# Two transformer layers: score maxima by groups of four heads, an operand tile of its own for the second half, modulation and weight splits at other places of the order

## The edit

- The maxima are sent on by groups of four heads (8 s1 tiles) and not by pairs (4 tiles). They are transposed unsplit; ACT then takes the high part from PSUM and DVE the low part. AHEAD falls from 16 to 14, s1 has three PSUM banks (it had two, and now shares them with the maxima), s2 two (it had three).
- In layer 0 the adaLN rows of the second norm and both gates are one step, among the first s1 steps; a gate is then one matmul of a row of ones with a finished row, and not three with the weights. The adaLN steps of layer 1 come at 12 to 31.
- The second half's modulated and split activations go into the tile `hpost`, and not into the first half's `hpre`; their norm, modulation and products are interleaved with those of the first half (`heads_steps`). The layer norm's statistics are taken tile by tile.
- The split of the weights' tails goes from DVE to POOL, all but the first one. In layer 1 POOL's weight splits wait until the first s1 tile is reduced.
- After attention, two of the five fc1 units of the first half, the second half's projection, the splits of the first half's hidden tile and parts of fc2 are interleaved.

```diff
-AHEAD = 16
+AHEAD = 14
 BLOCKS = NS // GROUP
-MX_RING = 4
+MX_RING = 2
...
-ADA_ROWS = ((0, 1), (3,), (4,))
-ADA_GATE = (None, 2, 5)
+ADA_PARTS = (((0, 1), (2, 3, 4, 5)), ((0, 1), (2, 3), (4, 5)))
+SEL_BY_ACT = ((1, 0, 1, 0, 1, 1, 0, 1), (1, 0, 1, 0, 1, 1, 0, 1))
...
+    steps = [("ada_c",), ("ada_load", 0, 0), ("w_load", 0, W_QKV0), ("w_load", 0, W_QKV1), ("x_load",), ("w_load", 0, W_QKV_TAIL),
+             ("ada_load", 0, 1), ("ada_load", 0, 2), ("b2_load",)]
+    steps += [("stats", 0, 0, 0), ("stats", 0, 0, 1), ("aggr", 0, 0, 0), ("sel_set",), ("ln", 0, 0, 0), ("tr", 0, 0, 0),
+              ("w_split", 0, W_QKV0), ("w_split", 0, W_QKV1), ("w_split", 0, W_QKV_TAIL)]
+    steps += [("stats", 0, 0, 2), ("stats", 0, 0, 3), ("aggr", 0, 0, 1), ("q_zero",), ("ada_row", 0, 0), ("ada_t", 0, 0),
+              ("ln", 0, 0, 1), ("mod", 0, 0, 0), ("split", 0, 0, 0)]
+    steps += [("w_load", 0, c) for c in FIRST_LOADS]
+    steps += heads_steps(0)
...
+def heads_steps(layer):
+    steps = [("qk", layer, 0, 2), ("tr", 0, layer, 1), ("qk_out", layer, 0, 2), ("qk", layer, 0, 0), ("mod", 0, layer, 1)]
+    steps += sel_steps(layer, 0, 2) + [("qk_out", layer, 0, 0), ("split", 0, layer, 1), ("qk", layer, 0, 1)]
+    steps += sel_steps(layer, 0, 0) + [("qk_out", layer, 0, 1), ("v", layer, 0), ("v_out", layer, 0)]
+    steps += [("qk", layer, 1, 2)] + sel_steps(layer, 0, 1) + [("qk_out", layer, 1, 2), ("v", layer, 1), ("v_out", layer, 1)]
+    return steps + sel_steps(layer, 1, 2)
...
+    at = [(-10, ("qk", layer, 1, 1)), (-9, ("qk_out", layer, 1, 1)), (-7, ("sel", layer, 1, 4)),
+          (-4, ("v", layer, 2)), (-3, ("v_out", layer, 2)), (-2, ("v", layer, 3)), (-1, ("v_out", layer, 3)),
+          (1, ("qk", layer, 1, 0)), (2, ("qk_out", layer, 1, 0))]
...
+    steps = []
+    for u in range(EARLY_FC1, PAIRS):
+        steps += [("fc1", layer, 0, u), ("fc1_out", layer, 0, u)]
+    steps += [("tro", layer, 1), ("tro_hi", layer, 1), ("tro_lo", layer, 1), ("gelu", layer, 0)]
+    steps += [("proj", layer, 2), ("hsplit", layer, 0, 0), ("proj", layer, 3), ("hsplit", layer, 0, 1), ("x1", layer, 2),
+              ("stats", 1, layer, 2), ("x1", layer, 3), ("stats", 1, layer, 3), ("aggr", 1, layer, 1), ("hsplit", layer, 0, 2)]
+    steps += fc2(0, 0, 1, 2) + [("ln", 1, layer, 1)] + fc2(1, 0) + [("tr", 1, layer, 1)] + fc2(1, 1, 2)
+    steps += [("mod", 1, layer, 1), ("split", 1, layer, 1)]
...
-            if s % PER_PAIR == PER_PAIR - 1:
-                m = s // PER_PAIR
-                for off, kind in zip((2, 3, 5, 5), ("mx_hi", "mx_lo", "mx", "mx_out")):
-                    at[t + off].append((kind, layer, m))
+            if s % PER_GROUP == PER_GROUP - 1:
+                for off, kind in zip((2, 2, 3, 3), ("mx", "mx_hi", "mx_lo", "mx_out")):
+                    at[t + off].append((kind, layer, s // PER_GROUP))
...
+WEIGHTS_AT = (
+    [(-8, ("w_split", 0, W_PROJ)), (-7, ("w_split", 0, W_PROJ_TAIL)), (-3, ("w_load", 0, W_FC1_1)), (-2, ("w_split", 0, W_FC1_0)),
+     (4, ("w_split", 0, W_FC1_1)), (5, ("w_load", 0, W_FC1_TAIL)), (5, ("w_load", 0, W_FC2_0)),
+     (8, ("w_split", 0, W_FC1_TAIL)), (12, ("w_split", 0, W_FC2_0)), (13, ("w_load", 0, W_FC2_1)), (13, ("w_load", 0, W_FC2_2)),
+     (20, ("w_split", 0, W_FC2_1)), (21, ("w_load", 1, W_QKV0)), (26, ("w_split", 0, W_FC2_2)),
+     (29, ("w_load", 1, W_QKV1)), (29, ("w_load", 1, W_QKV_TAIL)), (34, ("w_split", 1, W_QKV0)), (37, ("w_load", 1, W_PROJ)),
+     (38, ("w_split", 1, W_QKV1)), (41, ("w_split", 1, W_QKV_TAIL)), (45, ("w_load", 1, W_PROJ_TAIL)), (45, ("w_load", 1, W_FC1_0))],
+    [(-9, ("w_split", 1, W_PROJ)), (-8, ("w_split", 1, W_PROJ_TAIL)), (-7, ("w_split", 1, W_FC1_0)),
+     (-3, ("w_load", 1, W_FC1_1)), (-3, ("w_load", 1, W_FC1_TAIL)), (-2, ("w_split", 1, W_FC1_1)), (0, ("w_split", 1, W_FC1_TAIL)),
+     (5, ("w_load", 1, W_FC2_0)), (5, ("w_load", 1, W_FC2_1)), (8, ("w_split", 1, W_FC2_0)), (13, ("w_load", 1, W_FC2_2)),
+     (16, ("w_split", 1, W_FC2_1)), (24, ("w_split", 1, W_FC2_2))])
...
+EARLY_FC1 = 3
+ADA_AT = (
+    [(-14, ("ada_row", 0, 1)), (-13, ("ada_t", 0, 1)), (-12, ("ada_gate", 0, 2)), (-11, ("ada_gate", 0, 5)),
+     (-11, ("b2_gate", 0)), (-10, ("ada_load", 1, 0)), (12, ("ada_row", 1, 0)), (13, ("ada_t", 1, 0)), (13, ("ada_load", 1, 1)),
+     (20, ("ada_row", 1, 1)), (21, ("ada_gate", 1, 2)), (22, ("ada_t", 1, 1)), (21, ("ada_load", 1, 2)), (28, ("ada_row", 1, 2)),
+     (29, ("ada_gate", 1, 5)), (30, ("ada_t", 1, 2)), (31, ("b2_gate", 1))],
+    [])
...
-S1_BANKS, S2_BANKS, PV_BANK, LIN_BANKS = (0, 1), (2,3, 4), 5, (6, 7)
+S1_BANKS, S2_BANKS, PV_BANK, LIN_BANKS = (0, 1, 2), (3, 4), 5, (6, 7)
...
-        mx_part = sb("mx_part", (P, MX_RING, 2, 2, 2), F32R)
+        mx = sb("mx", (P, MX_RING, 2, GROUP))
+        mx_rows = hid[0:GROUP, 0, 0:2 * MX_RING, :].rearrange("j (r a) n -> j r a n", a=2)
...
+        def split_tail(eng, on, layer, chunk):
+            bias = W[layer]["b_qkv"] if chunk == W_QKV_TAIL else True
+            rows = 3 * TAIL + (2 if bias is not None else 0)
+            dst, cols = {W_QKV_TAIL: (w_qkv, 3 * C), W_PROJ_TAIL: (w_proj, C), W_FC1_TAIL: (w_fc1, FF)}[chunk]
+            raw = stage(layer, chunk)[0:rows, 0:cols]
+            eng.wait_ge(*chunk_in(layer, chunk))
+            if layer and chunk == W_QKV_TAIL:
+                qkv_over(eng)
+            if layer and chunk == W_PROJ_TAIL:
+                taken_out(eng, "proj", 0, TT - 1)
+            if layer and chunk == W_FC1_TAIL:
+                taken_out(eng, "fc1", 0, 1, PAIRS - 1)
+            if chunk in GATED:
+                eng.wait_ge(gate_ready, layer + 1)
+                on.tensor_tensor(raw, raw, gate[0:rows, layer, 0, :], ALU.mult).then_inc(w_tail_step, 1)
+                eng.wait_ge(w_tail_step, 4 * layer + 2)
+            if rows < KT_TAIL:
+                on.memset(dst[3 * TAIL:KT_TAIL, 4, 0:cols].bitcast(F32), 0.0).then_inc(w_zeroed, 1)
+                eng.wait_ge(w_zeroed, 1)
+            on.tensor_copy(dst[0:rows, 4, 0:cols], raw).then_inc(w_tail_step, 1)
+            eng.wait_ge(w_tail_step, 4 * layer + (1, 3, 4)[TAILS.index(chunk)])
+            low = slice(2 * TAIL, min(rows, 3 * TAIL + 1))
+            stacked = dst[low, 4, 0:cols]
+            on.tensor_tensor(stacked, raw[low, :], stacked.bitcast(F32), ALU.subtract).then_inc(w_tail, 1)
...
-                    r = pair_no(layer, m) % MX_RING
-                    pe.wait_ge(mx_lo, pair_no(layer, m) + 1)
+                    layer, g = args
+                    taken_out(pe, "s1", layer, PER_GROUP * g + PER_GROUP - 1)
                     ps, done = bank_to_fill(pe, *step)
                     for qt in range(2):
-                        last = tr(ps[0:4, P * qt:P * (qt + 1)], mx_part[:, r, qt, :, :].rearrange("p i a -> p (i a)").bitcast(F32), ident[:, :])
+                        last = tr(ps[0:GROUP, P * qt:P * (qt + 1)], mx[:, group_no(layer, g) % MX_RING, qt, :], ident[:, :])
...
                     ps, done = bank_to_fill(pe, *step)
-                    for k in range(3):
-                        rows = P if k < 2 else TAIL + 1
-                        last = mm(ps[:, 0:C], csil_bc[0:rows, k, :], buf[0:rows, k, b0:b0 + C], start=(k == 0), stop=(k == 2))
-                    last.then_inc(done, 1)
+                    mm(ps[:, 0:C], ones[32 * j:32 * j + 1, :], ada_rows[32 * j:32 * j + 1, 0:C], start=True, stop=True).then_inc(done, 1)
...
                 elif kind == "mx_lo":
-                    layer, m = args
-                    no = pair_no(layer, m)
-                    r = no % MX_RING
-                    taken_out(dve, "s1", layer, PER_PAIR * m + PER_PAIR - 1)
-                    dve.wait_ge(mx_hi, no + 1)
-                    v.tensor_tensor(mx_part[:, r, :, :, 1], mx[:, r, :, :], mx_part[:, r, :, :, 0].bitcast(F32),
-                                    ALU.subtract).then_inc(mx_lo, 1)
+                    layer, g = args
+                    G = group_no(layer, g)
+                    rows = mx_rows[:, G % MX_RING, :, :]
+                    ps, free = bank_filled(dve, "mx", layer, g)
+                    dve.wait_ge(mx_hi, G + 1)
+                    v.tensor_tensor(rows[:, 1, :], ps[0:GROUP, 0:HALF], rows[:, 0, :].bitcast(F32), ALU.subtract).then_inc(free, 1)
                 elif kind == "o_norm":
...
+                    fn(mx_rows[:, G % MX_RING, 0, :], ps[0:GROUP, 0:HALF], ACT.Copy).then_inc(mx_hi, 1)
...
+                elif kind == "w_split" and args[1] in TAILS:
+                    if args != (0, W_QKV_TAIL):
+                        main, tail = split_counts(*args)
+                        pool.wait_ge(w_low, main)
+                        split_tail(pool, g, *args)
+                        pool.wait_ge(w_tail, tail)
...
+                        taken_out(pool, "s1", layer, 0)
```

(53 more changed lines are left out.)

350 lines of the change are left out of this document (145 added, 205 removed).

## The program it belongs to

```python
ada = jax.nn.silu(c) @ W_ada + b_ada
shift_msa, scale_msa, gate_msa, shift_mlp, scale_mlp, gate_mlp = jnp.split(ada, 6, axis=-1)
h = _modulate(_layernorm(x), shift_msa, scale_msa)
qkv = (h @ W_qkv + b_qkv).reshape(b, l, 3, H, D)        # H = 16 heads, D = 18
scores = jnp.einsum('blhd,bmhd->bhlm', q * scale, k)
o = jnp.einsum('bhlm,bmhd->blhd', jax.nn.softmax(scores, axis=-1), v)
x = x + gate_msa * (o @ W_proj + b_proj)
h = _modulate(_layernorm(x), shift_mlp, scale_mlp)
mlp = jax.nn.gelu(h @ W_fc1 + b_fc1, approximate=True) @ W_fc2 + b_fc2
x = x + gate_mlp * mlp
```

## The kernel as it stood

| | |
|---|---|
| median of 3 runs | 387.39 us |
| the profiled execution's own time | 386.01 us |
| its span (core 7) | 384.2 us |
| spans of the 8 cores | 372.0 to 384.2 us |
| PE busy | 299.4 us (78%) |
| DVE busy | 219.9 us (57%) |
| ACT busy | 150.8 us (39%) |
| POOL busy | 91.9 us (24%) |
| chain that ended last | PE 58%, DVE 17%, issue 14%, ACT 6%, POOL 3% |
| of it, the low part of the maxima on DVE (mx_part, L1076) | 2% |

### Profiler output for the unedited kernel

The page is one execution under the profiler, slowest core; times in us unless marked ns, Lnnn a source line. Parts: engine busy times, 40 slices in busy tenths (PEclk is TensorE's granted clock), DMA queues, the critical chain, the costliest instruction groups (busy, mean ns, idle before and its releaser), DMA issues.

```text
span 384.2 us, 5771 instructions; the slowest of 8 cores (372.0 to 384.2 us)
## 1 busy us (share of the span) xinstructions
PE 299.4 (78%) x2030; PEld 219.3 (57%) x2030; DVE 219.9 (57%) x435; ACT 150.8 (39%) x329; POOL 91.9 (24%) x72
## 2 busy tenths in 40 slices
PE   0159578775899999879479974587999998894897
PEld 0129554533555556457479964564656555664896
DVE  4534520758674888640466856378886886304632
ACT  1122411121465666544511221322766675655120
POOL 5700000935322004110040629202600000100310
PEclk9999869885899999989788995999899999997899
DMA  6950000622220003130000122002000000000000
GB/s 142 286 111 0 3 0 1 177 64 70 79 72 0 3 4 93 38 104 2 0 2 1 47 63 61 2 0 78 3 3 3 3 1 3 2 0 2 17 17 31
DMA packets 11740, 15.22 MB, mean 40 GB/s; under 512 B 3312, under 2 KB 8916, under 8 KB 11712
## 3 DMA queue, kind: packets, MB, share of 16 engines
q1 hardware_dynamic: 11712, 14.85, 14.1%
HBM read 14.12 MB, written 0.59 MB: 38 GB/s over the span
## 4 chain that ended last, share of the span: by engine, by line
PE 58%; DVE 17%; issue 14%; ACT 6%; POOL 3%; DMA 1%; SPq 0%; DVEq 0%; ACTq 0%; POOLq 0%
PE ps L563 15%; PE ps L709 7%; PE ps L691 7%; PE ps L672 7%; PE ps L754 5%; DVE mx L1069 4%; PE ps L651 3%; PE ps L652 2%; PE ps L606 2%; PE ps L564 2%; DVE mx_part L1076 2%; PE ps L617 1%; PE ps L585 1%; DMA ident<-ident_const 1%; PE ps L679 1%
## 5 line engine op out<-in xcount | busy, mean ns | idle before, releaser
L1069 DVE TENSOR_REDUCE mx<-ps 128x1 f32<-128x512 f32 x128 | 84.8, 687 | 35.7 <-PE ps L672 34.3
L866 ACT ACTIVATE probs<-ps 128x512 f32<-128x512 f32 x128 | 74.4, 589 | 52.0 <-PE ps L691 51.3
L672 PE MATMUL ps<-k_stack,q_stack 128*128 128x512 f32 x128 | 56.7, 450 | 11.4 <-DVE mx L1069 10.9
L691 PE MATMUL ps<-q_stack,k_stack 128*128 128x256 f32 x256 | 60.9, 325 | 0.5 <-ACT probs L866 0.5
L691 PEld LDWEIGHTS ps<-q_stack,k_stack 128*128 128x128 f32 x256 | 41.6, 200 | 24.0 <-issue 19.7
L709 PE MATMUL ps<-probs,v_sb 128*32 128x256 f32 x512 | 41.6, 397 | 2.9 <-ACT probs L866 2.8
L672 PEld LDWEIGHTS ps<-k_stack,q_stack 128*128 128x128 f32 x128 | 25.1, 198 | 20.5 <-DVE mx L1069 14.6
L563 PE MATMUL ps<-hpre,w_qkv 128*108 128x256 f32 (+1 forms) x144 | 25.1, 323 | 10.1 <-DVE hpre L1036 10.1
L754 PE MATMUL ps<-w_fc,hid 128*128 128x288 f32 x216 | 32.5, 311 | 0.2 <-DVE hid L1127 0.2
L651 PE MATMUL ps<-qk_hi,sel 128*128 128x256 f32 x64 | 21.5, 355 | 13.5 <-issue 13.2
L754 PEld LDWEIGHTS ps<-w_fc,hid 128*128 128x128 f32 x216 | 31.6, 203 | 0.5 <-DVE hid L1127 0.5
(11 more groups left out here) (128 smaller groups left out, 448.7 us busy)
## 6 DMA issues: line engine op xcount, KB each, us to landing
w_stage<-L_cond_W_fc SPq DMA_DIRECT2D x4, 576.0 KB
w_stage<-L_cond_fc_w SPq DMA_DIRECT2D x4, 576.0 KB
uf<-L_cond_ada_w SPq DMA_DIRECT2D x3, 576.0 KB
probs<-L_cond_W_ada SPq DMA_DIRECT2D x2, 576.0 KB
q_stack<-hid SPq DMA_DIRECT2D x64, 2.0 KB
w_stage<-L_cond_W_qkv SPq DMA_DIRECT2D x2, 432.0 KB
residual<-x SPq DMA_DIRECT2D x2, 288.0 KB, 6.3
uf<-L_cond_W_ada SPq DMA_DIRECT2D x1, 576.0 KB
```

Source lines behind the costliest of these rows:

```text
L672: mm(ps[:, :], q_stack[:, i, p, q0:q0 + P], k_stack[:, p, :], start=True, stop=True).then_inc(done, 1)
L691: last = mm(ps[:, HALF * a:HALF * (a + 1)], k_stack[:, p, P * kt:P * (kt + 1)], q_stack[:, i, p, :], start=True, stop=True)
L866: fn(probs[:, n % 2, t % GROUP, :], ps[:, :], ACT.Exp, scale=SCALE).then_inc(free, 1)
L1069: v.tensor_reduce(mx[:, no % MX_RING, qt, i:i + 1], ps[:, :], AX.X, ALU.max, negate=True).then_inc(free, 1)
```

## Expected

PE, busy 78% of the span, was taken as the bound. Gains of 7 + 8 + 6 + 3 + 4 + 2 = 30 us, less 5 us given back, took 387 us to 362 us, with a range of 347 to 378 us.

## Measured

The edit saved 13.5% of the run time.

The changed kernel takes 333.27 us (median of 4 runs) against 386.93 us for the kernel before, measured beside it; the ratio is 0.8646 with a 95% interval of 0.8532 to 0.876. The profiled execution took 333.18 us, with a span of 331.4 us on core 3.

A forecast was written before the change was run, and what follows sets the result against it.

The forecast's parts named there:

- The feared exposure of the group's maxima: Attention's 16 groups: PE standing 2.5 us at each would lose 40 us, about 402 us; slower by over 2%: 0.04.
- the 5 us that were to be given back: Deducted from the gains for tails lengthening POOL's queue, two s2 banks, and work that only moves.
- The fill of layer 0: First s1 to first s2: 8 us gained, two thirds of the 11.6 us by which layer 0 exceeds layer 1.
- 7 us for the adaLN products: Before layer 0's first s1: 9.8 us of products leave PE's path and cost 3 us in the fill.
- 3 us for the order of the halves: Start of layer 0's attention: 3 us gained by the second half's own tile and an interleaved order.
- 6 + 2 us and 2 us: Layer 1's start 6 us, projection wait before it 2 us; POOL's splits moved from the first maxima 2 us.
- PE's wait of 5.5 us: Start of layer 1, ahead of the stacks: put down to one operand tile; part of some 6 us expected.
- The order after attention: Wait of 3.9 us before each layer's projection, partly filled by fc1 units and hidden splits: 2 us each, 4 us.
- 2 us for a low part: First maxima: DVE disturbed by POOL's splits, 2.3 us for four columns; moving those splits gives perhaps 2 us.

## Afterwards

### Why the prediction was wrong

The kernel went from 386.9 to 333.3 us, 53.7 us less; 25 us were forecast, with 347 us as the lower end of the range.

**The main cause.** PE stands less on the way into each attention and out of it, and so also runs less at half clock. In the two profiled executions PE's idle time fell by 26.1 us (84.8 to 58.7 us) and its busy time by 26.7 us (299.4 to 272.7 us) with nearly the same matmuls (2030 and 2003), at a mean granted clock of 0.920 and 0.979. Until the first s2 of layer 0 the changed kernel needs 62.0 us, the old one 95.0 us; from the last s2 of layer 0 to the first s2 of layer 1 it needs 68.8 us in place of 90.6. These two stretches make 54.8 us. The largest part of the change that was shown by itself is the interleaving of the second half with the first at the start of attention: with the old order alone put back the changed kernel took 349.1 us (15.8 us more), and added alone to the kernel before it made it 0.9701 times as long (11.5 us). Added together with the weight tails' splits on POOL it made 0.9404 (23 us).

**Right.** PE's idle time around the beginnings of attention is where the gain lies, and attention's middle gives nothing, as was said. The feared exposure of the group's maxima, up to 2.5 us at each of 16 groups, didn't come. Of the 5 us that were to be given back, 5.1 us were measured in the two middles, but that match is luck: from first to last s2, layer 1 went from 72.1 to 74.4 us on every core, while the 84.0 and 86.8 us of layer 0 are those of the slowest cores and the medians of the 8 cores are 85.7 and 85.8 us. The fill of layer 0 was forecast 8 us shorter and was 11.9 us shorter (9.5 us by the medians). The reasons given for it, DVE's tail splits and the adaLN work of layer 1, weren't confirmed one by one.

**Where it failed: a wait of PE was priced at its own length, and by one row.** For layer 0 the forecast had 7 us for the adaLN products and 3 us for the order of the halves, 10 us up to the first s1; it was 21.1 us (16.9 us by the medians of the cores). The 3 us were taken from one wait of 3.2 us ahead of the second half's first product. But the old order also had waits of 2.0 and 1.6 us, and while PE stood its granted clock fell: the stretch from the first q/k product to the adaLN products took 28.3 us with PE busy 21.1 us at a mean clock of 0.85, and takes 18.5 us with 16.6 us busy at 1.00. That is 9.8 us in place of 3, and 4.5 us of them are the same 120 matmuls at the higher of the two levels, 2.4 and not 1.2 GHz. With the old order put back, the stretch was 29.8 us, with 21.6 us busy at 0.83. A wait costs its length and the slower matmuls behind it. The Trainium skill, "TensorE: Matmul & The Clock Gate", Part 1, says that the clock follows how busy PE has been; these stretches agree, and a fall that it does not explain stands in the last section. How much the clock adds differs by core: with the old order put back, one execution had the same three waits on core 2, where PE was busy 21.6 us, and on core 0, where it was busy 17.2 us. The slowest core sets the time, so the kernel pays the dear case.

**The adaLN products.** They did leave the way to the first s1, 9.8 us. But their place is worth nothing in the end: with them back ahead of the first s1, in the cheaper form, and layer 1's back at their old steps, the first s1 was 5.4 us later and the time 334.7 us in place of 333.3. What stands ahead of s1 or among the first s1 is paid once either way. The 7 us stood for the right stretch, but for a cause of which at most the cheaper form is left.

**Between the attentions and in the second fill.** 6 + 2 us and 2 us were forecast; 14.8 and 7.0 us were measured. The stretch from layer 1's first q/k product to its first s1 went from 30.6 us (18.2 busy, clock 0.83) to 21.1 us (17.0 busy, 0.92). The prediction put PE's wait of 5.5 us there down to the one operand tile of both halves. That reading was wrong: DVE was busy with the norm of the second half, two steps of which took 1.20 and 2.48 us beside a weight split of POOL, and PE's operand stood behind them. With the old order put back into the changed kernel, where POOL is quiet at this place and the steps take 0.41 us, the wait was 1.0 us; with the interleaved order added to the kernel before it was still 5.4 us. So POOL's waiting for the first s1 tile removed part of this wait; the statistics taken tile by tile can have done the rest, and neither was tried alone. The order after attention was forecast at 4 us for both layers, from a wait of 3.9 us in each; with the old order there alone, the changed kernel took 343.0 us, 9.7 us more. Again half-clock matmuls came on top of the wait: six of the projection took 1.78 us where they now take 1.03 us.

**DVE's queue at the first maxima.** The prediction gave 2 us for a low part that took 2.3 us beside a split of POOL. What was missed is that such things stand one behind another. With the tails' splits back on DVE alone, the changed kernel took 356.4 us, 23 us more: PE stood 3.7, 2.9, 3.8 and 8.9 us for reductions behind a tail's steps. Ahead of two of these waits DVE had stood for a load (2.2 and 5.8 us), and three of its copies took 2.6 to 2.75 us beside POOL in place of 0.31 and 0.75. This is not a gain of that size over the old kernel: tails moved to POOL there gave 4 us. With pairs of heads and the old low part back, the changed kernel took 342.8 us, 9.6 us more, though the same new maxima gave the kernel before nothing (ratio 1.0035, up to 1.0071). Most of that difference is in the trace: added to the kernel before, they shortened the fills (3.7 and 3.4 us by the medians of the cores) but moved a DVE step of the second half under a split of POOL, where 32x256 took 2.71 us and not 0.42, and the stretch between the attentions grew by 5 us. In the changed kernel POOL is quiet there.

**What adds up and what is open.** Halves and tails together won 23 us from the old side; the order after attention, the maxima and the adaLN places cost 9.7, 9.6 and 1.4 us from the new side. That is 44 of 53.7 us, but the sum mixes prices taken in two kernels and so is a guide, not a proof. What wasn't isolated: the gates' cheaper form, the places of the loads and splits, POOL's wait for the first s1 tile of layer 1, the statistics tile by tile, and how the parts work together. That POOL's quiet is what lets the maxima by groups pay is read from the traces and was not tried by an edit.

### What to carry to other kernels

Price a wait of PE at its length and at the slower matmuls behind it: take the same instructions' busy time from a stretch at full clock, and look at every core, since the same waits cost 0.5 us of clock on one and 4.9 us on another. When PE waits for an engine, read what stood ahead of the awaited step in that engine's queue, and what ran beside it: the 5.5 us here were two steps of a norm. A step in an in-order queue is dear by what stands behind it, so an engine that everything waits for should hold no step whose load may not have landed or that stretches beside POOL; test such parts by taking them out of the new kernel as well as by adding them to the old one, since here one part was worth 4 us one way and 23 us the other, and another nothing and 10.

### What the runs showed of the hardware that was not expected

- DVE beside POOL. Operations of DVE with operands in SBUF stretched while POOL ran a weight split: with the old maxima in the changed kernel a subtraction of 128x4 took 150 ns at best and 1799 ns at worst; with the tails on DVE a copy of 98x288 took 2.60 us in place of 0.31 and one of 98x1152 2.75 us in place of 0.75. Not every one did: with the new maxima added to the kernel before, a DVE subtraction of 128x512 that began 0.01 us ahead of POOL's took its usual 0.68 us, and POOL's 3.13 us in place of some 2.65. A stretched step ended when POOL's did: the low part of 2.30 us in the kernel before at 269.30 us, POOL's operation at 269.28 us. Reductions from PSUM (668 to 693 ns over 128) and the subtraction with one operand in PSUM (401 to 413 ns over 16) did not stretch. The Trainium skill, "SBUF — State Buffer", Terms, describes one port pair that DVE and GpSimd share as an exclusive lock, "the loser **fully blocks**"; these rows agree.
- The clock fell although PE was busy. In the changed kernel, layer 0, on core 3 (columns: stretch in us and its length, PE busy and its instructions, granted clock, share of DMA, GB/s), it was at half from about 50 to 60 us, after two stretches of 5 us in which PE was busy 3.8 and 4.7 us:

```profile
40.00:45.00 5.00, 3.78 (x28) 1.00 0.00 0
45.00:50.00 5.00, 4.69 (x34) 0.96 0.24 57
50.00:53.00 3.00, 3.00 (x12) 0.50 0.37 128
...
59.00:62.00 3.00, 3.00 (x19) 0.85 0.03 7
```

The adaLN products and the one-row gate matmuls lie in the second stretch. They can't be the whole reason: core 5 of the same execution ran the same steps, was a little less busy in both stretches (3.5 and 4.6 us), and kept the full clock:

```profile
45.00:50.00 5.00, 4.56 (x41) 1.00 0.00 0
50.00:53.00 3.00, 3.00 (x16) 1.00 0.70 194
```

Five other cores fell to half for 3.4 us at this place and core 6 did not fall. What decides it is open.
